# Statistics of z and a slot's last states moved from VectorE to ScalarE, and the products with C placed apart from their scans

### Which function is being tuned?

```python
x = x + tanh(g_xattn) * ssm(ctx_1024, layernorm(x))       # z = layernorm(x), scan over ctx
x = x + tanh(g_ffn)   * moe(layernorm(x))                 # 8 experts, top 2, and a shared one

# ssm, per sequence: DI = 512 channels, DS = 16 states, L = 512 steps
x  = in_proj_w @ ctx;  u = silu(conv4(x) + conv_b)
dt_lo, B, C = split(x_proj_w @ u)
delta = softplus(dt_proj_w @ dt_lo + dt_proj_b)
state = state * exp(delta_t * A) + (delta_t * u_t) * B_t  # a recurrence over t, 512 x 16 states
y_t   = sum over the 16 states of state * C_t
y     = (y + D * u) * silu(z)
```

### What was edited?

DVE loses `stats_z` and the copies of last states, and its products with C get times of their own in the table (`weigh_d`), so they are no longer tied to their scan. ScalarE gets both: `stats_z` has two passes over each of the four rows of z, a copy with a sum (512 columns, in place), then, once the four means stand, squares of z less the mean with a sum, in halves of 256 columns; each of these squares waits for the one before. `keep` copies a slot's last states out of `decay` before its buffer is written again, and the exps wait for that copy. POOL adds the two half sums and takes the mean of them (one small instruction more in a chain of three). The identity matrix moves into another tile's space. `PLAN` is replaced as a whole.

```diff
+Z_STEPS = 3 * NW + 1
+DVE_WEIGHS = tuple(r for r in range(NR4) if r not in POOL_WEIGHS)
+def keeps(i):
+    return sum(goes_on(PLACES[j][0]) and not weighs_on_pool(j) for j in range(before_slot(i) // NR4 * NR4 + NR4))
...
     "stats_z": [
-        [2.2, 2.4, 2.6, 2.8],
+        [3.2, 3.4, 3.6, 3.8],
...
+    "weigh_d": [
+        [3.5, 4.333, 7.333, 8.5, 11.5, 12.5, 15.333, 16.5],
...
-                  "comb read", "down read", "gelu", "first_decay")
-DVE_DUE = by_slot("conv", "stats_z", "mean read", "scale_x", "lg read", "shares", "mix read", "up read", "gate", "biases")
+                  "comb read", "down read", "gelu", "first_decay", "stats_z")
+DVE_DUE = by_slot("conv", "mean read", "scale_x", "lg read", "shares", "mix read", "up read", "gate", "biases", "weigh_d")
...
             def affine_z(b):
-                pool.wait_ge(z_stats, 2 * NW * (b + 1))
+                pool.wait_ge(z_stats, Z_STEPS * (b + 1))
...
                     pool.wait_ge(carried, carries(i + 1))
+                    pool.wait_ge(kept, keeps(i + 1))
...
+            def keep(i):
+                v, c, p, r = PLACES[i]
+                if goes_on(v) and not weighs_on_pool(i):
+                    k, n = p * TILES[v], COLS[v]
+                    nc.scalar.activation(carry[:, c * NR4 + r, k:k + TILES[v], None],
+                                         decay[:, i % 2].rearrange("p (q n) -> p q n", n=n)[:, :, n - 1:n], ACT.Copy).then_inc(kept, 1)
...
                         act.wait_ge(weighed_dve, weighs(i - 1, False))
+                    keep(i - 2)
                 reset(i)
+                if i > 1 and kept_of(i - 2):
+                    act.wait_ge(kept, kept_of(i - 2))
...
+            def stats_z(b, k):
+                pair = range(2 * (k % 2), 2 * (k % 2) + 2)
...
+                if k < 2:
+                    for c in pair:
+                        nc.scalar.activation(z[:, c, :], z[:, c, :], ACT.Copy, accum_out=z_sum[:, c:c + 1]).then_inc(z_stats, 1)
+                if k == 1:
+                    act.wait_ge(z_stats, Z_STEPS * b + NW)
+                    nc.scalar.activation(z_ln[:, 1], z_sum[:], ACT.Copy, scale=-1.0 / L).then_inc(z_stats, 1)
+                if k > 1:
+                    for c in pair:
+                        for half in range(2):
+                            act.wait_ge(z_stats, Z_STEPS * b + NW + 1 + 2 * c + half)
+                            nc.scalar.activation(z_scrap[:], z[:, c, half * L // 2:(half + 1) * L // 2], ACT.Square, bias=z_ln[:, 1, c:c + 1],
+                                                 accum_out=z_var[:, c, half:half + 1]).then_inc(z_stats, 1)
...
-                if goes_on(v) and not weighs_on_pool(i):
-                    steps[0] += 1
-                    last.then_inc(scan_step, 1)
-                    dve.wait_ge(scan_step, steps[0])
-                    k = p * TILES[v]
-                    last = nc.vector.tensor_copy(carry[:, j, k:k + TILES[v], None],
-                                                 to.rearrange("p (q n) -> p q n", n=n)[:, :, n - 1:n])
                 last.then_inc(scanned, 1)
...
-                nc.vector.bn_stats(z_stat[:, c, :], z[:, c, :]).then_inc(z_stats, 1)
-                dve.wait_ge(z_stats, 2 * w + 1)
-                nc.vector.bn_aggr(z_mv[:, c, :], z_stat[:, c, :]).then_inc(z_stats, 1)
...
+                    if name == "weigh_d":
+                        weigh(START[v] + NR4 * (k // len(DVE_WEIGHS)) + DVE_WEIGHS[k % len(DVE_WEIGHS)])
 
             for slot in range(START[NU]):
                 what_is_due(slot)
                 scan(slot)
-                if not weighs_on_pool(slot):
-                    weigh(slot)
             what_is_due(START[NU])
```

More of the change, by code:

```diff
@@ L157 @@
+        [83.27, 84.06, 100.99, 101.26],
     ],
     "x_proj": [
[L159 to L164, removed]
+        [-5.45],
+        [3.74],
+        [21.9],
+        [48.94],
+        [84.17],
+        [106.01],
     ],
     "dt": [
[L167 to L172, removed]
+        [-3.81, -3.47, -3.34, -2.91],
@@ L173 @@
+        [4.68, 4.87, 7.06, 7.2],
+        [26.17, 26.38, 26.78, 28.95],
+        [50.55, 50.77, 51.03, 54.21],
+        [85.42, 85.64, 85.87, 90.14],
+        [107.63, 107.77, 107.91, 108.54],
     ],
     "mean_p": [
[L175 to L180, removed]
+        [20.59],
+        [33.85],
+        [66.11],
+        [100.63],
+        [115.59],
+        [131.01],
     ],
     "mean": [
-        [19.67],
-        [38.25],
-        [64.41],
@@ L186 @@
-        [95.64],
-        [119.49],
-        [130.05],
+        [20.94],
+        [38.39],
+        [67.36],
+        [101.14],
+        [121.51],
+        [131.6],
     ],
     "var_p": [
[L191 to L196, removed]
+        [22.86],
+        [39.52],
+        [69.46],
+        [102],
+        [121.68],
+        [132.41],
     ],
     "var": [
[L199 to L202, removed]
@@ L203 @@
-        [120.91],
-        [132.83],
+        [26.06],
+        [40.2],
+        [70.16],
+        [102.6],
+        [121.85],
+        [132.77],
     ],
     "lg_t": [
[L207 to L212, removed]
+        [27],
+        [45.56],
+        [83.09],
+        [103.84],
+        [122.12],
+        [134.1],
     ],
     "lg": [
[L215 to L220, removed]
+        [27.39],
@@ L256 @@
         [],
[L257 to L259 removed]
+        [-1.94],
+        [20.06],
+        [41.68],
         [],
@@ L430 @@
-        [122.667],
-        [128.304],
+        [25.2],
+        [41.5],
+        [71.5],
+        [104.5],
+        [124.375],
+        [128.407],
     ],
     "var read": [
-        [23.25],
-        [42.5],
-        [68.667],
-        [98.833],
-        [123.333],
-        [128.348],
+        [28.286],
+        [42.667],
+        [72.333],
+        [104.833],
+        [124.5],
+        [128.444],
     ],
     "lg_t read": [
-        [25.6],
-        [44.5],
-        [69.2],
-        [100.5],
@@ L446 @@
-        [124.667],
-        [128.391],
+        [28.857],
+        [47.667],
+        [85.333],
+        [105.667],
+        [124.625],
+        [128.481],
     ],
     "share_exp": [
-        [26.333],
-        [45.5],
-        [69.8],
-        [101.6],
-        [126.333],
-        [128.522],
+        [30.5],
+        [48.8],
+        [87.286],
+        [106.4],
+        [128.259],
+        [128.926],
     ],
     "comb read": [
-        [28.333],
-        [46.5],
-        [72.667],
-        [103.667],
@@ L1038, in reset, with kept_of @@
                                      zeros[:, 0:TILES[v]], ACT.Copy)
+            def kept_of(i):
+                mine = [j for j in range(i + 1) if goes_on(PLACES[j][0]) and not weighs_on_pool(j)]
+                return len(mine) if i in mine else 0
+            def keep(i):
[4 more added lines that the diff above has]
+                                         decay[:, i % 2].rearrange("p (q n) -> p q n", n=n)[:, :, n - 1:n], ACT.Copy).then_inc(kept, 1)
             def exps(i):
```

414 lines of the change are left out of this document (207 added, 207 removed), and 70 rows, old and new, of the table PLAN.

### What does the profiler show before the change?

One profiled execution on the slowest core, in us unless ns is written; L12 is line 12 of the kernel. 1 busy time (PEld: TensorE's weight loads), 2 busy tenths in 40 slices (PEclk: granted clock), 3 DMA queues, 4 the chain that ended last, 5 costly groups with the idle time before them and its releaser, 6 DMA issues.

```text
span 657.4 us, 7506 instructions
## 1 busy us (share of the span) xinstructions
PE 507.8 (77%) x2304; PEld 254.5 (39%) x2304; DVE 507.1 (77%) x560; ACT 398.7 (61%) x757; POOL 494.3 (75%) x240
## 2 busy tenths in 40 slices
PE   5505535688897788954499799975997997989998
PEld 4202211246462355611143233331443443656766
DVE  4577898767999899986877999967879779873211
ACT  4549667788635776494478654454798855671340
POOL 4289999879998859897939989979677799950000
PEclk9657777869797897966599889966999799899989
DMA  2596723543265231346521323054310644001001
GB/s 81 166 388 200 244 64 129 195 176 114 80 210 174 80 117 35 99 165 240 164 90 59 128 86 108 24 193 156 125 61 22 225 160 134 11 1 59 22 17 48
DMA packets 39940, 79.70 MB, mean 121 GB/s; under 512 B 5977, under 2 KB 12761, under 8 KB 39900
## 3 DMA queue, kind: packets, MB, share of 16 engines
q1 hardware_dynamic: 39900, 79.23, 35.7%
HBM read 62.17 MB, written 17.04 MB: 120 GB/s over the span
## 4 chain that ended last, share of the span: by engine, by line
PE 30%; DVE 28%; issue 15%; ACT 13%; POOL 10%; DMA 3%; ACTq 0%; POOLq 0%; DVEq 0%; SPq 0%
DVE decay L1220 10%; PE wk L1528 7%; PE wk L1514 7%; POOL ring L979 7%; DVE ring L1220 6%; PE y_ps L1449 4%; ACT decay L1055 3%; PE wk L1465 3%; DVE ring L1234 3%; DVE u L1246 2%; ACT L1024 2%; DMA dd<-dd_scratch 2%; ACT z L1090 2%; POOL ring L1001 2%; PE wk L1490 1%
## 5 line engine op out<-in xcount | busy, mean ns | idle before, releaser
L979 POOL TENSOR_TENSOR ring<-dd,b_in 128x2048 f32<-128x2048 f32 x64 | 289.2, 4531 | 12.2 <-issue 8.9
L1055 ACT ACTIVATE decay<-dd,a_neg 128x255 f32<-128x255 f32 (+1 forms) x384 | 188.1, 533 | 40.6 <-DVE ring L1220 40.4
L1001 POOL TENSOR_TENSOR ring<-ring,c_in 128x2048 f32<-128x2048 f32 x32 | 144.8, 4525 | 21.9 <-DVE ring L1220 20.7
L1220 DVE TENSOR_TENSOR_SCAN ring<-decay,ring 128x1024 f32<-128x1024 f32 x64 | 144.6, 2278 | 13.6 <-ACT decay L1055 7.0
L1220 DVE TENSOR_TENSOR_SCAN decay<-decay,ring 128x1024 f32<-128x1024 f32 x64 | 146.2, 2285 | 11.2 <-ACT decay L1055 7.8
L1514 PE MATMUL wk<-xc,w_down 128*128 128x256 f32 (+1 forms) x432 | 133.3, 463 | 6.4 <-DVE xc L1302 3.8
L1528 PE MATMUL wk<-h,w_up 128*128 128x256 f32 (+1 forms) x432 | 136.0, 471 | 0.5 <-DVE h L1395 0.5
L1449 PE MATMUL y_ps<-ring,fold 128*32 128x256 f32 (+1 forms) x768 | 79.4, 560 | 60.7 <-DVE ring L1234 60.4
L1514 PEld LDWEIGHTS wk<-xc,w_down 128*128 128x128 f32 x432 | 81.1, 193 | 55.6 <-issue 44.5
L1528 PEld LDWEIGHTS wk<-h,w_up 128*128 128x128 f32 x432 | 83.5, 198 | 44.3 <-issue 35.2
L1234 DVE TENSOR_TENSOR ring<-decay,c_in 128x1024 f32<-128x1024 f32 x64 | 78.4, 1225 | 7.0 <-DVE decay L1220 0.5
(11 more groups left out here) (105 smaller groups left out, 444.3 us busy)
## 6 DMA issues: line engine op xcount, KB each, us to landing
dd<-dd_scratch SPq DMA_DIRECT2D x64, 256.0 KB, 3.1
dd<-dd_scratch SPq DMA_DIRECT2D x32, 512.0 KB, 4.2
b_in<-bc_scratch SPq DMA_DIRECT2D x8, 512.0 KB, 5.6
c_in<-bc_scratch SPq DMA_DIRECT2D x8, 512.0 KB, 4.4
dd_scratch<-dd_out SPq DMA_DIRECT2D x16, 256.0 KB, 3.2
z<-in_x SPq DMA_DIRECT2D x4, 1024.0 KB, 7.3
x<-in_xT SPq DMA_DIRECT2D x4, 1024.0 KB, 6.6
dd_scratch<-dd_out SPq DMA_DIRECT2D x8, 512.0 KB, 4.2
```

Source lines behind the costliest of these rows:

```text
L979: nc.gpsimd.tensor_tensor(two, dd[:, j % DD_RING:j % DD_RING + 2, None, n:2 * n].broadcast_to([P, 2, TILES[v], n]), b_in[:, None, g % BC_R ...
L1001: nc.gpsimd.tensor_tensor(two, two, c_in[:, None, g % BC_RING].broadcast_to([P, 2, WIDE]), ALU.mult).then_inc(weighed_pool, 2)
L1055: last = nc.scalar.activation(decay[:, i % 2, q * n + 1:(q + 1) * n], dd[:, j % DD_RING, 1:n], ACT.Exp, scale=a_neg[:, c, r, k:k + 1])
L1220: last = nc.vector.tensor_tensor_scan(to, decay[:, i % 2], ring[:, i % RING], 0.0, ALU.mult, ALU.add)
```

### What were the times without the change?

| | |
|---|---|
| median of 3 runs | 658.73 us |
| the profiled execution, its own time | 659.18 us |
| its span, first to last instruction | 657.4 us |
| mean granted TensorE clock | 0.846 |
| busy PE, DVE, POOL, ACT | 507.8, 507.1, 494.3, 398.7 us |
| first scan begins, last product with C ends | 36.25 us, 588.77 us |

### Faster or slower?

New time over old: 0.9829, so faster.

The changed kernel takes 647.43 us (median of 4 runs, 646.51 to 649.20) against 658.70, the median of the kernel before with a fourth run (658.67) added: ratio 0.9829, 95% interval 0.9804 to 0.9854, 11.3 us faster. The forecast was 652.0 us, 6.7 faster, with a range of 642 to 665. Sign and range hold; the size was six tenths of what came. The profiled execution took 649.20 us, its span 647.5.

A forecast was written before the change was run, and what follows sets the result against it. DVE and POOL were taken to share the bound, leading in different stretches, with PE leading the last stretch and the tail. -6.4 - 1.4 - 3.8 - 3.1 + 2 + 2 + 3.5 = -7.2 from 659.2 gave 652.0 us, range 642 to 665.

The forecast's parts named there:

- The moved work: Statistics (-6.4) and last-state copies (-1.4) leave DVE; ScalarE's new work costs 2 and batch 0's later silu 2.
- Gates, router and tail: Gates -3.8, unit 4's router with two gates moved behind the last product -3.1, longer tail +3.5 us.
- A: Rival: DVE waits for ScalarE's statistics pieces, each 6.4 us paid in full for 3.2 saved; about 670 us, chance 0.19.
- the gap behind ACT's piece: Between slots 35 and 36: DVE waits some 1.2 us; a gap not over 2 us was a sign of being right.
- Gates: Two gates behind the products their sums need wait 7.5 us in all; two scans put ahead, half taken: 3.8 us gained.
- Statistics and ScalarE's pieces: Batches 1 and 3 gain 2 x 3.2 = 6.4 us on DVE; ScalarE's 6.4 us a batch costs 2, with `keep`s.
- the cover: Between slots 35 and 36, DVE's two slots of 7.0 us stand against ScalarE's 8.2, so DVE waits some 1.2.
- Copies: Last-state copies off DVE save 0.18 us for each of 16 slots; only unit 4's eight count, 1.4 us gained.
- Batch 0: The silu of z comes at about 50.3 instead of 48.59, where POOL leads: 2 us lost, bounds 0 and 3.
- Router and gates of unit 5: Unit 4's router and two gates go behind the last product, 6.3 us fewer before it; half taken, 3.1 gained.
- Tail: Behind the last product: last gate 1.6 later, first `up` waits 4.7 for the variance, 1.3 and 1.5 given back: +3.5 us.
- last product at 575 to 580: Sign of being right: the last product at about 575 to 580 us, where it was 588.77.

The follow-up runs named there:

- the order alone: The changed kernel's new table, with statistics and copies of last states kept on DVE as in the kernel before: 653.62 us, ratio 0.9886 to the kernel before.
- the four ninths left out: The changed kernel without four of the nine expert terms in each of unit 3's four up products: 638.29 us, ratio 0.9658 to the kernel before.

### Why was the prediction right, and where it was not?

**In the sum.** The moved work was forecast at -6.4 - 1.4 + 2 + 2 = -3.8; on top of the new order it brings -3.8 (0.9886 to 0.9829). Gates, router and tail were forecast at -3.8 - 3.1 + 3.5 = -3.4; the order alone brings -7.5. So the moved work came out right as a whole and the order at less than half. The first is luck: no run that prices a term of it agrees with the sum (statistics 5.5 less 7.6 instead of 6.4 less 4, copies alone nothing). The second doesn't add up either: gates, router and tail as measured below make -7.4 + 0 + 5.6 = -1.8 of the order's -7.5. The rest, some 6 us, no run places; the two further gates, with 5.9 us of wait before, may be a part of it.

**The signs.** Two of the forecast's own signs of being wrong came. DVE's waits for exps rose by 16.8 us (14.8 to 31.6), and more than 8 was to speak for A; 10.1 of it goes with the statistics, the rest is there with them on DVE too. And the tail is 78.4 us, over 76. Of the signs of being right, the two gates lost their waits as forecast, and unit 1's slots came closer together (from 76.3 to 68.1 us), but unit 4's did not (75.9 to 81.9), and the gap behind ACT's piece is 2.54 us, where none over 2 was to be. That the time lies in the range is thus in part luck: terms failed in opposite directions.

**Gates: the term that was mis-sized.** Taken: half of 7.5, "since POOL is as busy as DVE there". Measured: 7.4. POOL is busy there too, but a wait of DVE holds back scans whose buffers POOL and ScalarE need next (my reading; only the 7.4 us are measured). Half for want of knowledge was the wrong choice; the upper bound was the value.

**Statistics and ScalarE's pieces.** Relief of DVE taken at 6.4, measured 5.5; ScalarE's work taken at 4, batch 0 included, measured 7.6. The step that failed is the cover: "two slots to do meanwhile, 7.0 in all; ACT needs ... 8.2". The piece was 7.8 us instead of 6.4 (the exps behind it took 1.28, not the 1.67 of unit 0 that the forecast read), the scan behind it waited 2.54, and over the whole phase DVE waited 10.1 us more for exps than with the statistics on DVE. Rival A's mechanism is thus at work, but a piece isn't paid in full: 7.6 us against 5.5, not 12.8 more. The forecast also read 450 to 520 us, where batch 3 falls, as led by DVE with 62.08 us, and passed over PE's 61.91 beside it; what batch 3 alone is worth no run shows. The Trainium skill's rule that sends adds and multiplies to VectorE ("ScalarE: Activation LUTs", "Rules for kernel authors") is neither borne out nor contradicted by these runs: 7.6 us on ScalarE and 5.5 on VectorE are closer than the intervals can tell apart.

**Copies.** Taken at 1.4; alone nothing, and with the statistics a part of 3.8. So the terms don't add.

**Batch 0.** Forecast 2 us late: the silu of z begins at 51.05 instead of 48.59, behind a table load. Unit 0 is 3.4 us longer, but as much with the statistics on DVE (slot 16 at 105.0 there, at 104.5 in the changed kernel), so most of it seems to belong to the order.

**Router and gates of unit 5.** Taken at 3.1; slots 112 to the last product take 63.1 us where they took 62.4, so nothing of it is seen. PE's ups of unit 3 hold DVE up there, as the four ninths left out showed.

**Tail.** Taken at +3.5 (bounds 0 and 9), measured +9.8, or +5.6 at a like clock. I had counted waits, and left out most of the work that moves along: a second sum with its first term (u times D) and the logits. PE's busy time alone grew by 4.6 at a clock of 0.95 (62.45 to 67.09). The chain of two sums and two gates over one buffer wasn't seen either.

**What I left out.** That the new table puts expert work off. Up to slot 104 PE is busy 40 us less, behind it 30 us more, and that makes the stages unreadable one by one; my "last product at 575 to 580" (measured 569.1) and "first `up` 13 us behind it" (16.2) both missed, the second also for the chain of two sums and two gates.

### What carries over to other kernels?

Where two engines wait for each other, price a move between them by what it costs on either when left out altogether, not by the busy time it takes off one: here 5.5 and 7.6 us, not to be told apart, so that the largest part of the change was worth nothing alone. Look first for an instruction that waits right behind the work it depends on, at the head of an in-order queue: two gates, put two scans later, brought 7.4 us. And when a table is replaced as a whole, compare how much work of each engine lies before a given point; a stage that got shorter may only have put its work off.

### What was new about the hardware?

A ScalarE pass with a sum along the row leaves an instruction of its own behind it, which reads the accumulator: 0.19 us, 12 of them a batch, 48 in the trace. With one waiting for the other, squares of 256 columns, 0.51 us each, began 0.63 us apart. The forecast's 0.47 was the mean duration of a pass of that size without a sum, of another function.
